# A graph-attention kernel on one core: shorter stage ends, another operation between mask and cast, and the eighth row statistics moved behind the rank one-hots

**Trace summary.** The page is one execution under the profiler, slowest core; times in us unless marked ns, Lnnn a source line. Parts: engine busy times, 40 slices in busy tenths (PEclk is TensorE's granted clock), DMA queues, the critical chain, the costliest instruction groups (busy, mean ns, idle before and its releaser), DMA issues.

```text
span 966.8 us, 26867 instructions
## 1 busy us (share of the span) xinstructions
PE 867.4 (90%) x6056; PEld 734.8 (76%) x6056; DVE 886.8 (92%) x3110; ACT 806.2 (83%) x2459; POOL 685.1 (71%) x965
## 2 busy tenths in 40 slices
PE   4999999999983999999999999999998999999997
PEld 1677677777762888878888887888887888888886
DVE  8999999999988799999999999999998988888888
ACT  2999999999993888888888888888887988888885
POOL 4777777767732777777777777777777777777773
PEclk9999999999995899999999999999999999999999
DMA  3788888888864466666666666666666666666663
GB/s 116 241 292 290 273 286 297 280 284 288 285 233 126 124 170 168 176 165 174 178 163 171 171 167 171 176 172 172 167 172 158 186 174 175 172 174 174 171 175 100
DMA packets 199504, 188.63 MB, mean 195 GB/s; under 512 B 21602, under 2 KB 172506, under 8 KB 199448
## 3 DMA queue, kind: packets, MB, share of 16 engines
q1 hardware_dynamic: 183063, 154.43, 51.6%
q0 software_dynamic: 16384, 33.55, 14.9%
HBM read 111.01 MB, written 76.89 MB: 194 GB/s over the span
## 4 chain that ended last, share of the span: by engine, by line
issue 32%; DVE 26%; POOL 24%; ACT 7%; PE 6%; DMA 4%; POOLq 0%; DVEq 0%; ACTq 0%
POOL a_h L899 24%; DVE n_stats L653 6%; DVE e_count L611 4%; DMA a_h<-h_rows,a_idx 4%; ACT n_h L690 3%; DVE e_hot L605 2%; DVE n_q L639 2%; DVE e_put L632 2%; DVE e_one L625 1%; PE p_q L773 1%; DVE t_left L830 1%; DVE t_slots L827 1%; ACT n_q L679 1%; ACT n_hT L674 1%; DVE a_att L956 1%
## 5 line engine op out<-in xcount | busy, mean ns | idle before, releaser
L899 POOL DMA_INDIRECT a_h<-h_rows,a_idx x512 | 490.7, 958 | 179.0 <-issue 146.3
L1015 ACT ACTIVATE a_T<-p_tab 128x512 f32<-128x512 f32 x256 | 152.6, 596 | 63.3 <-PE p_tab L1075 57.1
L1054 PEld LDWEIGHTS p_q<-a_res,a_hot 128*98 128x98 f32 x1024 | 139.2, 165 | 37.1 <-DVE a_mean L969 11.6
L1054 PE MATMUL p_q<-a_res,a_hot 128*98 128x132 f32 x1024 | 158.8, 278 | 9.3 <-DVE a_res L975 7.2
L1021 ACT ACTIVATE a_off<-iota_f,place_col 128x98 f32<-128x98 f32 x512 | 161.8, 367 | 0.0
L690 ACT ACTIVATE n_h<-n_x,n_bias,n_rstd 128x128 f32<-128x128 f32 (+1 forms) x392 | 160.3, 481 | 0.3 <-POOL n_bias L593 0.3
L1064 PE MATMUL p_hT<-a_q,a_T 98*128 98x128 f32 x1024 | 157.1, 276 | 0.7 <-ACT a_T L1015 0.7
L1072 PE MATMUL p_tab<-ident,a_h 128*128 128x128 f32 x512 | 104.7, 286 | 45.4 <-DMA a_h<-h_rows,a_idx 41.8
L1064 PEld LDWEIGHTS p_hT<-a_q,a_T 98*128 98x128 f32 x1024 | 136.1, 192 | 1.4 <-ACT a_T L1015 1.1
L1081 PE MATMUL p_rank<-kv_w,a_T 128*128 128x256 f32 x512 | 132.8, 382 | 0.0
L1081 PE MATMUL p_tab<-kv_w,a_T 128*128 128x256 f32 x512 | 131.7, 380 | 0.0
(11 more groups left out here) (122 smaller groups left out, 1533.3 us busy)
## 6 DMA issues: line engine op xcount, KB each, us to landing
a_q<-q_rows SPq DMA_DIRECT2D x256, 98.0 KB
a_x<-in_x SPq DMA_DIRECT2D x255, 98.0 KB
out<-a_out SPq DMA_DIRECT2D x255, 98.0 KB
n_x<-in_x SPq DMA_DIRECT2D x48, 512.0 KB, 4.2
h_rows<-n_h SPq DMA_DIRECT2D x48, 512.0 KB, 5.1
q_rows<-n_q SPq DMA_DIRECT2D x48, 512.0 KB, 5.1
a_h<-h_rows,a_idx POOLq DMA_INDIRECT x512
n_x<-in_x SPq DMA_DIRECT2D x1, 384.0 KB
```

What stands on the lines that cost most here:

```text
L899: pool.indirect_dma_start(a_h[0:rows, b, j, :], None, h_dram, bass.IndirectOffsetOnAxis(ap=a_idx[0:rows, b, j:j + 1], axis=0)).then_inc(sa ...
L1015: act.activation(a_T[:, bh % 2].rearrange("p a b -> p (a b)"), p_aT[bh % 2][:], ACT.Relu).then_inc(sa_Tc, 1)
L1054: last = pe.matmul(p_sum[0:BUCKET, j * W:(j + 1) * W], a_hot[:, bp, j, :], a_res[:, c, j, :], start=True, stop=True)
```

**Timings so far.**

| what | us |
|---|---|
| time before, median of 3 | 969.6 (969.45 to 970.96) |
| the profiled execution: its own time, and its span | 968.57, 966.8 |
| VectorE busy, ScalarE busy, TensorE busy, GpSimd busy | 886.8, 806.2, 867.4, 685.1 |
| VectorE's 49 reductions `e_count`: first and last start | 12.1, 274.5 |
| VectorE's eight `bn_stats` of a group (L653), together | 1.63 |
| VectorE's last products `e_put` end | 278.88 |
| TensorE's last `place`: 8 products, start and duration | 279.99, 0.63 |
| ScalarE's copy `t_low` of the last table: start and duration | 281.34, 0.59 |
| VectorE's copies of the same size from PSUM (L639), mean | 0.672 |
| VectorE's `dst_col` of the first 128 buckets: start and duration | 304.43, 0.23 |
| GpSimd's 512 gathers (L899): mean, idle in front of them by issue | 0.958, 146.3 |
| GpSimd's first and last gather, start | 306.40, 951.98 |
| TensorE's granted clock, mean | 0.983 |

**Task.**

```python
def _layernorm(x, axis=-1, eps=1e-05):
    m = jnp.mean(x, axis=axis, keepdims=True)
    v = jnp.var(x, axis=axis, keepdims=True)
    return (x - m) / jnp.sqrt(v + eps)

# x: 50000 x 128 f32; src, dst: 50000 edges (int32), sorted by dst; qW, kW, vW: 128 x 128
h = jnp.maximum(_layernorm(x, axis=-1), 0.0)
q = (h[src] @ qW).reshape(-1, 4, 32)
k = (h[dst] @ kW).reshape(-1, 4, 32)
v = (h[dst] @ vW).reshape(-1, 4, 32)
expAtt = jnp.exp(jnp.clip(jnp.einsum('ehd,ehd->eh', q, k), -10.0, 10.0))
attNorm = segment_sum(expAtt, src, num_segments=50000)[src]
att = expAtt / (attNorm + 1e-08)
out = x + segment_sum((att[:, :, None] * v).reshape(-1, 128), src, num_segments=50000)
```

**Change tried.** Six edits. (1) The one-hots of group g+2 (`hot`) come between the mask and the cast of group g, where they came behind the cast. (2) `e_one` is formed ahead of the eighth `bn_stats` of the group, and the two products that read it come behind that. (3) The last table's `t_low` is copied by VectorE instead of ScalarE, and TensorE places the last group ahead of a group's transposes. (4) `t_last` is reduced within the second round of the squeeze instead of ahead of the first. (5) The first 16 gathers take their indices from `dst_col` itself, where ScalarE copied them to `a_idx` first; they wait for `dst_col` alone, and ScalarE's eight copies and the four steps that held only them fall away. (6) The gather of the 512th bucket, which holds no node, is left out.

```diff
--- before.py
+++ after.py
@@ -88,6 +88,7 @@
     TAIL = N - (NP - 1) * 2 * BUCKET
     assert N <= NB * BUCKET and 0 < TAIL <= BUCKET < 128 == SLOTS and NP % DEEP == 0
     assert NB == FIELDS * 128 and 1 << BITS > CAP and FIELDS * BITS <= 24 and FIELDS * CAP == 64 and SPANS[-1] == NG
+    assert FILLED == NB - 1 and AHEAD <= DEEP
     assert 0 < EVEN < LAST < 128
     assert 128 * N <= 1 << 23 and FULL < ET - 1 and REST > 0
     assert (N - ND * GN) % EG == 0 and ND <= NG <= ND + 1 and ND % GB == 0
@@ -616,14 +617,25 @@
                 dve.wait_ge(se_seen, g + 1)
                 dve.tensor_tensor(e_rank[:, g % GB, :], e_count[:, g % GB, :], mask_i[:, EG * g:EG * g + EG],
                                   ALU.bitwise_and).then_inc(se_rank, 1)
+
+            def row(g):
                 dve.wait_ge(se_rank, g + 1)
                 dve.tensor_copy(e_row[:, g % GB, :], e_rank[:, g % GB, :]).then_inc(se_row, 1)
 
-            def put(g):
-                b, at, width = g % GB, slice(EG * g, EG * g + EG), FIELDS * CAP
+            def place(g):
+                b, width = g % GB, FIELDS * CAP
                 dve.wait_ge(se_row, g + 1)
                 dve.tensor_tensor(e_one[:], ranks_b[:], columns_of(e_row[:, b], width),
                                   ALU.is_equal).then_inc(se_one, 1)
+
+            def moments(g, lo, hi):
+                b, parts = g % GB, parts_of(g)
+                for j in range(lo, hi):
+                    last = dve.bn_stats(n_stats[0:parts, b, j, :], n_x[0:parts, b, j, :])
+                return last
+
+            def put(g):
+                b, at, width = g % GB, slice(EG * g, EG * g + EG), FIELDS * CAP
                 need(dve, se_placed, g - GB + 1)
                 dve.wait_ge(se_one, g + 1)
                 if g == 0:
@@ -646,14 +658,17 @@
                     rank(g)
                     if g + 2 < NG:
                         hot(g + 2)
+                    row(g)
                 if dense(g):
                     parts = parts_of(g)
                     dve.wait_ge(sn_x[b], 16 * (g // GB) + (32 if parts % 16 else 16))
-                    for j in range(EG):
-                        last = dve.bn_stats(n_stats[0:parts, b, j, :], n_x[0:parts, b, j, :])
-                    last.then_inc(sn_stats, 1)
+                    moments(g, 0, EG - 1)
                 if dense(g - 3) and g - 3 < HANDED:
                     keep(g - 3)
+                if ranked:
+                    place(g)
+                if dense(g):
+                    moments(g, EG - 1, EG).then_inc(sn_stats, 1)
                 if ranked:
                     put(g)
 
@@ -699,9 +714,6 @@
                     norm(0, 4)
                 if dense(g2):
                     turn(1)
-                if g + 1 == SPANS[-1]:
-                    table_scalar(act, len(SPANS) - 2)
-                if dense(g2):
                     keep()
                 if dense(g):
                     b, parts = g % GB, parts_of(g)
@@ -784,11 +796,10 @@
                 if g + 1 < NG:
                     pe.wait_ge(se_unit, g + 2)
                     count(g + 1, g + 1 in SPANS)
-                if dense(g - 2):
-                    turn(g - 2, 1)
                 if g == NG - 1:
                     place(g)
                 if dense(g - 2):
+                    turn(g - 2, 1)
                     project(g - 2, 0)
                 if dense(g - 1):
                     turn(g - 1, 0)
@@ -807,6 +818,10 @@
 
         def table_vector(dve, q):
             at = slice(EG * q, EG * q + EG)
+            if q == len(SPANS) - 2:
+                dve.wait_ge(se_placed, SPANS[q + 1])
+                dve.wait_ge(st_all, FIELDS * q)
+                dve.tensor_copy(t_low[:], tab[q % 2][:, :, :, 1, :]).then_inc(st_low, 1)
             dve.wait_ge(st_low, q + 1)
             for f in range(FIELDS):
                 dve.scalar_tensor_tensor(t_all[:, f, at], tab[q % 2][:, f, :, 0, :], PIECE, t_low[:, f],
@@ -821,7 +836,6 @@
         def squeeze_vector(dve):
             table_vector(dve, len(SPANS) - 2)
             dve.wait_ge(st_all, FIELDS * (len(SPANS) - 1))
-            dve.tensor_reduce(t_last[:], t_all[:, :, :, CAP - 1], AX_XY, ALU.max).then_inc(st_last, 1)
             for r in range(ROUNDS):
                 source = t_left[:] if r else t_row[:, 0]
                 dve.max(t_slots[:, 0, 8 * r:8 * r + 8], source).then_inc(st_top, 1)
@@ -829,6 +843,8 @@
                 if r + 1 < ROUNDS:
                     dve.match_replace(t_left[:], t_slots[:, 0, 8 * r:8 * r + 8], source, 0.0).then_inc(st_left, 1)
                     dve.wait_ge(st_left, r + 1)
+                if r == 1:
+                    dve.tensor_reduce(t_last[:], t_all[:, :, :, CAP - 1], AX_XY, ALU.max).then_inc(st_last, 1)
                 if r == ROUNDS // 2:
                     dve.wait_ge(st_last, 1)
                     dve.wait_ge(st_count, FIELDS)
@@ -893,12 +909,18 @@
 
             def step(m, b):
                 k = DEEP * m + b
-                hold(pool, sa_idx, k + 1)
+                if isinstance(k, int) and k < DEEP:
+                    columns_now, at = dst_col, 2 * k
+                else:
+                    columns_now, at = a_idx[:, b], 0
+                    hold(pool, sa_idx, k + 1 - DEEP)
                 for j in range(2):
-                    rows = 64 if isinstance(k, int) and 2 * k + j >= FILLED else SLOTS
-                    pool.indirect_dma_start(a_h[0:rows, b, j, :], None, h_dram,
-                                            bass.IndirectOffsetOnAxis(ap=a_idx[0:rows, b, j:j + 1], axis=0)
+                    if isinstance(k, int) and 2 * k + j >= FILLED:
+                        continue
+                    pool.indirect_dma_start(a_h[:, b, j, :], None, h_dram,
+                                            bass.IndirectOffsetOnAxis(ap=columns_now[:, at + j:at + j + 1], axis=0)
                                             ).then_inc(sa_h[b], 16)
+            pool.wait_ge(s_dst, 1)
             attend(pool, step)
 
         def attend_vector(dve):
@@ -1026,7 +1048,7 @@
                                    a_off[:, bh % 2].rearrange("p a b -> p (a b)"), ACT.Relu, scale=-1.0,
                                    bias=one_col[:]).then_inc(sa_hot, 1)
                 mi, bi, ki = later(m, b, AHEAD, DEEP)
-                if there(ki, NP):
+                if there(ki, NP) and not (isinstance(ki, int) and ki < DEEP):
                     need(act, sa_T, ki - DEEP + 1)
                     act.activation(a_idx[:, bi, :], dst_col[:, bass.ds(2 * ki, 2)], ACT.Copy).then_inc(sa_idx, 1)
 
@@ -1034,7 +1056,7 @@
                 act.wait_ge(s_dst, f + 1)
                 act.wait_ge(s_placed, f + 1)
             filled(0)
-            attend(act, step, first=-AHEAD, pauses=[(f * LOOPS // FIELDS - 1, filled) for f in range(1, FIELDS)])
+            attend(act, step, first=-4, pauses=[(f * LOOPS // FIELDS - 1, filled) for f in range(1, FIELDS)])
 
         def attend_tensor(pe):
             def slots_of(f):
@@ -1067,7 +1089,7 @@
                 mh, bh, kh = later(m, b, 3, DEEP)
                 if there(kh, NP):
                     need(pe, sa_Tc, kh - 1)
-                    pe.wait_ge(sa_h[bh], 32 * mh + 32)
+                    pe.wait_ge(sa_h[bh], 32 * mh + (16 if isinstance(kh, int) and 2 * kh + 1 >= FILLED else 32))
                     for j in range(2):
                         pe.transpose(p_aT[bh % 2][:, j * 128:(j + 1) * 128], a_h[:, bh, j, :], ident[:])
                     pe.wait_ge(sa_hot, kh + 1)

```

**After the run.** New time over old: 0.9937, so faster.

The changed kernel takes 963.4 us (median; 962.5 to 964.3). The ratio to the kernel before is 0.9937, 95% interval 0.9926 to 0.9948, so about 6.1 us less, where 12.5 us less was forecast. The profiled execution took 963.9 us, with a span of 962.2 us.

The account below looks back on a forecast made before the run. The prediction took VectorE to bound the first stage where the change acts, and summed 10 + 1.5 + 0.6 + 0.4 = 12.5 us less, for 957.1 us, with a range of 953.5 to 963.0 us.

Parts of the forecast that it names:

- 1.5 us at the last table: Last table: with `t_low` copied by VectorE, `t_all` can start near 280.4 us, not 281.96, 1.5 us less.
- 0.6 us at the first gather: First gather, indexed straight from `dst_col`: starts about 0.6 us earlier, and this passes through whole to the end.
- 0.4 us from the dropped gather: Last stage: the dropped gather frees 1.25 us of GpSimd, of which 0.4 us is gained.
- the first term: VectorE's order in the first stage: 0.29 us per group x 37, about 10.5 us, counted as 10 us less.
- 0.12 us for the cast: First stage, VectorE: one-hots between mask and cast hide the cast's chained start, about 0.12 us less per group.
- 0.17 for the products: First stage, VectorE: one statistics operation between `e_one` and its products hides their wait, some 0.17 us less per group.
- the overlap: First stage: ScalarE has idle time to give, 10.2 us in front of 30 copies, about 0.35 us per group.
- a little: First stage: what ScalarE or TensorE may take back, for which 10 us is counted instead of about 10.5.
- The forecast's own way to the other side: First stage: later casts and products delay TensorE, holding ScalarE's copies; groups grow 0.1 us to 5.57, about 972 us total.
- The last ten groups: End of the first stage: ScalarE makes all copies there, so it is expected to bind and the saving be lost.
- moving `t_last`: Squeeze rounds of the last table: moving `t_last` saves nothing, as the rounds stay a chain.
- that backlog: Last stage: TensorE and VectorE still have their backlog of the last pairs, so the dropped gather brings only 0.4 us.

**Why half of the forecast gain came.**

The forecast had four terms: 10 us from VectorE's order in the first stage, 1.5 us at the last table, 0.6 us at the first gather, 0.4 us from the dropped gather; 12.5 us in all. About 6.1 us came (963.4 us instead of 969.6, ratio 0.9937). The direction was right; the first term came out as 3.3 us (ratio 0.9937 with all edits, 0.9971 with only the four at the ends; in the traces the last reduction `e_count` starts 3.37 us earlier).

**The main cause: TensorE and ScalarE waited for each other, and that was read as spare time.** In the changed kernel TensorE works 5.12 us a group and then waits 0.30 us for ScalarE's copy of the projection's first half, before it can project the second half into the same PSUM bank; ScalarE waits 0.35 us in front of that copy for the projection. Neither can use its wait, since the one wait is the other's work, so the pair needs 5.42 us. VectorE needed 5.48 before. The loop reached VectorE through GpSimd: behind its copy ScalarE computes `n_rstd`, GpSimd needs that before it starts `e_unit`, and `e_unit` held VectorE's `e_one` (0.66 us instead of 0.41). Only 0.06 us a group could be gained in most groups, not 0.29. Of the 3.37 us, 1.6 were won by the eighth reduction (48.39 us instead of 49.95), before VectorE ran into the loop, 2.8 in the next 32 groups, a part of it behind VectorE's pauses for a table, and 1.0 was given back in the last groups. When only the place of the second half's projection in TensorE's order was changed, behind 0.46 us of placing, the groups fell to 5.18 us and the kernel took 956.5 us (ratio 0.9859). The same move in the kernel before, where VectorE sets 5.48, gave a ratio of 1.0005. The two together show the cause: the gain on VectorE was there, and the loop behind it kept 7 us of it.

**The size of VectorE's gain was right.** The forecast said 0.12 us for the cast and 0.17 for the products, 0.29 a group, from starts of dependent operations 0.21 and 0.52 us apart. With the loop opened by that move the groups went from 5.48 to 5.18 us; where nothing held `e_one` and no table came between, they took 5.28 to 5.31 us with only the cast put back and 5.35 to 5.37 with only the eighth statistics put back, so that the cast gave about 0.12 us and the products about 0.18. The last reduction started 10.9 us earlier (263.62 instead of 274.51), where 0.29 x 37 (10.7; the forecast has 10.5) had been summed and 10 counted.

**The step that failed** was the overlap: the forecast said that ScalarE had idle time to give, 0.35 us per group, and let ScalarE or TensorE take back "a little", 0.5 us of 10.5. They took back some 7. The row that it rests on, 10.2 us of idle time in front of 30 of ScalarE's copies, names who ended the idle time: TensorE's projection. The kernel before had the row of that projection too (by line, 100 to 260 us):

```profile
L773 PE MATMUL p_q<-q_w,n_hT 128*128 128x128 f32 x464 | 65.3, 284 | 8.1 <-ACT n_q L679 7.4 <-DVE n_q L639 0.8
```

It waits for ScalarE's copy, and only 0.8 us of its idle time, 0.03 a group, is put down to VectorE, the engine that the change made faster. Two rows that name each other as releaser are a round trip. The forecast took one of them as a margin, and did not ask for the period that TensorE and ScalarE would have by themselves. The forecast's own way to the other side did not come either: that later products would delay TensorE, and a group grow to 5.57 us. From 100 to 260 us TensorE has no idle time in front of its placing, and the groups took 5.42 us.

**The two edits on VectorE do not add.** With the eighth statistics put back the last reduction started at 270.74 us, with the cast put back at 272.12, with both edits in at 271.14, with neither at 274.62. Either alone brings VectorE to the loop's pace or close to it; the other has little left to take. In time, each alone took 964.8 and 965.0 us (ratios 0.9950 and 0.9948), both 963.4 (0.9937), neither 967.2 (0.9971); the intervals of the first three overlap.

**The last ten groups** gave nothing, as forecast: ScalarE, which copies both halves there, is full at 5.43 us. They even cost a little. In the kernel before VectorE came to them 4.4 us later and did them in 5.26 us until it met ScalarE's pace in the last ones; in the changed kernel it is at ScalarE's pace from the start, and the eight periods from the fortieth reduction on average 5.43 us instead of 5.31, 1.0 us given back.

**The ends** were worth 2.8 us (ratio 0.9971, 0.9960 to 0.9983, with the ends alone changed), against 2.5 forecast. In the profiled executions the first use of the last table came 1.72 us nearer to the last reduction (1.5 forecast; with the ends alone changed it was 1.54, so the rest is the group's own shorter order), and the first gather 0.83 us nearer to that (0.6 forecast). All of the 0.83 lies between `dst_col` and the gather (1.97 us before, 1.15 after); from `t_all` to `dst_col` it is 22.47 us before and 22.46 after, so moving `t_last` gave nothing, as forecast. The dropped gather's 0.4 us can be read at the end of the last stage, in TensorE's timeline of the kernel before (1) and of the changed one (2), where the last pair's transposes begin and where the last product runs:

```profile
955.44 0.41 PE L1072 MATMUL p_tab<-ident,a_h 128*128 128x128 f32 x2 [0.46 <-DMA a_h<-h_rows,a_idx]
...
962.95 0.66 PE L1054 MATMUL p_q<-a_res,a_hot 128*98 128x132 f32 x4 [1.43 <-DVE a_res L975]
```

```profile
950.24 0.38 PE L1094 MATMUL p_tab<-ident,a_h 128*128 128x128 f32 x2
...
957.78 1.17 PE L1076 MATMUL p_q<-a_res,a_hot 128*98 128x132 f32 x4 [1.43 <-DVE a_res L997]
```

Before, the last pair's transposes (955.44) wait 0.46 us for their gather; in the changed kernel (950.24) they wait for nothing, since TensorE is behind with the pairs ahead of them, and begin 4.27 us behind the 511th gather's start instead of 4.71. The rest of the 1.25 us that the dropped gather frees is lost to that backlog, as forecast. In these two executions even that does not show in the span, since the last product took 1.17 us in the changed kernel (granted clock 0.50) and 0.66 before (1.00). Over all profiled executions, with 0.51 us taken off where the last product was slow, the 511th gather's start is 16.1 us from the end in both kernels without the edit (before, and before with the projection moved) and 15.3 to 16.2 us, 15.6 on average, in the five with it: some 0.4 us, in a spread of 0.9. No run took this edit alone.

**What stays open:** the profiled execution of the changed kernel lost 1.2 us between the first and the 511th gather (5.92 us earlier at the first, 4.76 at the last), where the work is the same. From the first gather to the 511th it is 644.3 to 646.1 us over the profiled executions of all seven kernels, in no order that follows the edits. It is not explained here.

**What to carry to other kernels.**

Before idle time of an engine is counted as a margin, look at what ended it, and at what ended the idle time of that one: if each names the other, as here, the period of the pair cannot fall below the work of the round (here TensorE's from the second half's projection to the end of the next first half's, and then ScalarE's copy), and the idle time is part of it. Work out that period for every pair that shares a buffer, and compare it with the period of the engine that binds now; the smallest gap is what a faster engine can bring per group (here 0.06 us), beyond the few groups by which it can run ahead. Then the gain is bought with a move in the order of the second engine: independent work into the wait, here 0.46 us of placing.

**What the runs showed of the hardware.**

An operation of VectorE with two inputs in SBUF was held by GpSimd's operation that reads SBUF. `e_one` takes 0.41 us by itself, 0.66 when it starts 0.38 us before GpSimd's `e_unit` ends, and 1.27 in one of the changed kernel's last groups (timeline of VectorE):

```profile
236.67 1.27 DVE L628 TENSOR_TENSOR e_one<-ranks_b,e_row 128x512 bf16<-128x512 bf16 x1
```

There `e_unit` ran from 235.76 to 237.65, and `e_one` ended at 237.94; in both cases it ends 0.28 to 0.29 us after `e_unit`. The statistics ran beside `e_unit` at their usual pace: from the start of seven of them to the start of the next operation it took 1.36 us, as much as in the last group, where no `e_unit` runs. The other way round, GpSimd's `n_gap` took 0.39 us beside `e_put` in the kernel before and 0.20 us in the changed one, where it runs beside `e_count`, which reads PSUM. The Trainium skill, page "SBUF — State Buffer", section "Who interferes with whom", says that a `tensor_tensor` with both inputs in SBUF contends with GpSimd's reads, and that the later of two such operations is blocked until the first is done; the durations here agree. In this kernel the hold was where VectorE's waiting showed, not what set the period: with the second half's projection moved on TensorE `e_one` took 0.40 to 0.43 us in the groups 4 to 39, although no operation had been moved on VectorE or GpSimd.

The granted clock of TensorE can fall in the last microseconds of a kernel: over the last 4.3 us of the changed kernel it was 0.50 (1.2 GHz), after products of 0.66 us with pauses of 1.43 us between them, and the last product took 1.17 us. The kernel before had the same pauses and kept 1.00 (2.4 GHz) up to that product's end, so the 0.51 us differ between executions that do the same work.
